# Recurrent layer with a mixture of experts: logits with the turned x stationary, high parts of late weights among the last groups, and the two ends of the recurrent part written out

## The chip, the cores and the metric

The kernel runs on one core of a Trainium2 chip. The metric is the time of one execution on the device in microseconds (us). Engines: PE is TensorE, which multiplies matrices; DVE is VectorE; ACT is ScalarE; POOL is GpSimd; SP is SyncE, which here only starts transfers. Each engine works through its own list of instructions in order, and the lists meet at semaphores.

## What is computed

The input x has 8 x 1024 tokens of width 256. Cut to what matters:

```python
xn = layernorm(x)                                   # 8192 tokens x 256
s  = recurrent(xn)
g  = silu(experts(xn))
out = x + s * g

def experts(x):                                     # 8 experts, 256 -> 512 -> 256, the best 2 of each token
    logits = x @ router_w.T                         # 8 a token
    top_vals, top_idx = top_k(logits, 2);  w = softmax(top_vals)
    y[e] = square(relu(x @ w1[e])) @ w2[e]
    return sum_k w[k] * y[top_idx[k]]

def recurrent(x):                                   # widths 256, 384, 512
    gate, v = split(rmsnorm(x, gamma1) @ W_in.T)
    v = causal_conv4(v) + conv_b
    forget, inp = split(v @ W_gates.T + b_gates)
    alpha = exp(-8 * softplus(forget_base) * sigmoid(forget))
    beta  = sqrt(1 - alpha**2 + 1e-6)
    h = scan(alpha, beta * sigmoid(inp) * v)        # h[t] = alpha[t] h[t-1] + in[t]
    x = x + (gelu(gate) * h) @ W_out.T
    gate2, v2 = split(rmsnorm(x, gamma2) @ W_grow.T)
    return x + (gelu(gate2) * v2) @ W_shrink.T
```

## The kernel before

It is written by hand, engine by engine; no scheduler moves anything. The order of an engine's instructions is that of its Python code, and loops that a Fori marks run on the chip. Three functions follow each other. All products of the second and third are made in fp32r from a high part (ACT's rounded copy) and a low part (DVE's or POOL's difference to it): hi x hi, lo x hi, hi x lo.

**`normalise_and_route`** (the profile's 0 to 155 us) walks over 16 groups of 512 tokens. A group: DVE takes statistics (L445, L449), ACT two square roots (`deviations`, L288 and L289), DVE the normalised rows (L463, in `finish`) and SP stores them; PE turns them (`transposes`, L368, eight blocks of 128 x 128 into xT_ps), ACT copies them to xT (L309). `logits` (L378) then holds rT, the turned router weights, still and moves 512 tokens of xT past it, so the logits come out turned, 8 rows of 512; ACT copies them to lgT (`copy_logits`, L294), and PE turns them back (`turn_logits`, L383) into lg_ps, whence DVE keeps them (`keep_logits`, L469). PE's order in the loop is transposes(g), logits(g-1), turn_logits(g-2). Beside it the experts' weights come in 16 pieces of 1024 columns: ACT makes the high part of each (`high_weights`, L298), POOL the low part (L279), from piece 2 on after the last group; the last BY_DVE = 4 low parts are DVE's, in the place loop. When the last logits are kept, DVE picks the best two experts of each token and works out slots (L518 to L554: compares, sums, and five casts or small integer operations, L549 to L553), and the place loop (107 to 152) sorts tokens into tiles of one expert each.

**`experts`** (155 to 662 us): 136 tiles of 128 slots, one every 3.5 us or so, in a ring of 8.

**`recurrent_and_mix`** (662 to 1432 us): 16 blocks of 512 tokens, B = 512, in `period(p, par)`. Period p holds the parts of several blocks: `s1` (W_in, one chunk into one bank of A_ps), `s2` (W_gates) of block p, `s3` (W_out, tokens into O_ps), `s4` (`turn`, L1105, turns the rows of the second norm into T_ps) of block p-1, `s5` (W_grow) and `s6` (W_shrink) of block p-2. ACT has the high parts, sigmoids, gelus, `decay` (alpha), `root` (beta), `squares` of the second norm; DVE the low parts (`low_v` L1501, `low_gv` L1578, `low_gh` L1563, `low` L1464), the convolution (`convolve` L1477, L1480), the scans (`recur`, L1549), `admit` (L1524), `multiply` (L1571), hawk adds (L1517), mlp adds (L1509) and the output chain (L1541, L1544). POOL makes the second norm's r2 with a power (L1660) and starts the eight indirect gathers of the experts' rows of a block (L1671).

Before the first period the recurrent weights must be turned, too: `prepare` turns 15 batches of 512 columns, 6 of them ahead of or among the first chunks of block 0 and the others inside period 0, all through the two banks of O_ps, with ACT's copy (L1347) and DVE's low part (L1439) of each; `rates` makes log_rate from forget_base by some twenty small DVE instructions (L1446 to L1457) in period 0. Only block 0 is at work in period 0; block 1 starts at its end. After block 15's `s2` three more periods, p = 16 to 18, drain the pipe by the same code, with the parts of absent blocks left out.

## Time and profile before

| | us |
|---|---|
| median of the runs | 1432.34 |
| lowest and highest of 3 | 1430.78, 1435.56 |
| the profiled execution's own time | 1434.37 |
| its span in the trace | 1432.5 |
| PE busy | 1281.6 (89% of the span) |
| DVE busy | 1069.7 (75%) |
| ACT busy | 850.4 (59%) |
| POOL busy | 380.7 (27%) |

The span is the time between the first and the last recorded instruction. The granted clock of PE is given in parts of full speed: 1.00 is its upper level, 0.50 its lower. An engine's busy time counts where it executes; what it waits for stands in brackets or in the table of waits. A row of the timeline with xN stands for N like instructions in a run, and its second number is the time from the start of the first to the end of the last.

### The profile page before, as it was taken

Reading aid. Unit: us, or ns where it says so; the run is one execution under the profiler, and the core shown is the slowest. Engines: PE = TensorE matmul, PEld = TensorE weight load, DVE = VectorE, ACT = ScalarE, POOL = GpSimd, SP = SyncE. Lnnn points to the kernel's source line nnn. Section 1 sums busy time; section 2 is a strip of 40 time slices with the busy share of each in tenths; the row PEclk is TensorE's granted clock in tenths of the full one; section 3 lists DMA queues with packets and bytes.
Section 4 is the critical chain, followed back from the end, with each engine's and each line's share of the span. In section 5 each row is a group of like instructions: output and inputs, shape, how many; then the busy total and the mean of one; then the engine's idle time right before and its main releaser. Section 6 shows DMA issues by size and latency. Waiting matters only on the chain. (4 is left out here: it accounts for less than half of the span.)

```text
span 1432.5 us, 27444 instructions
## 1 busy us (share of the span) xinstructions
PE 1281.6 (89%) x7522; PEld 1088.6 (76%) x7523; DVE 1069.7 (75%) x2269; ACT 850.4 (59%) x1721; POOL 380.7 (27%) x614
## 2 busy tenths in 40 slices
PE   5834599999999999997778999999999999999966
PEld 2402488888888888886567888888888888888865
DVE  7879656566665666564567898998899988898864
ACT  3549344444444444444477787777787777787743
POOL 1060533333333333310002221122221122221122
PEclk9965699999999999998889999999999999999998
DMA  7950152222222222211011122222122222121222
GB/s 235 293 177 0 56 166 89 73 70 73 73 73 70 73 73 73 70 56 52 30 45 37 37 85 68 85 89 64 55 82 68 84 88 60 57 82 55 70 74 74
DMA packets 95094, 115.80 MB, mean 81 GB/s; under 512 B 10808, under 2 KB 84288, under 8 KB 95040
## 3 DMA queue, kind: packets, MB, share of 16 engines
q1 hardware_dynamic: 82368, 80.52, 17.4%
q0 software_dynamic: 12672, 34.62, 8.3%
q8 instruction: 27, 0.44, 0.1%
q14 instruction: 27, 0.22, 0.0%
HBM read 80.50 MB, written 34.60 MB: 80 GB/s over the span
## 5 line engine op out<-in xcount | busy, mean ns | idle before, releaser
L795 ACT ACTIVATE h_hi<-hT_ps 128x256 fp32r<-128x256 f32 x272 | 89.8, 381 | 226.6 <-PE hT_ps L731 226.6
L836 DVE TENSOR_TENSOR h_lo<-hT_ps,h_hi 128x256 fp32r<-128x256 f32 x272 | 102.8, 419 | 109.9 <-ACT h_hi L795 109.9
L1660 POOL TENSOR_TENSOR r<-n,minus_half 128x4 f32<-128x4 f32 x16 | 16.7, 1045 | 579.8 <-ACT scaled L1355 579.8
L744 PE MATMUL y_ps<-w_hi,h_hi 128*128 x544 | 154.7, 284 | 1.1 <-DVE h_lo L836 1.0
L829 DVE TENSOR_TENSOR h<-h_ps,relu 128x512 f32<-128x512 f32 x136 | 94.0, 692 | 80.9 <-ACT relu L788 80.9
L746 PE MATMUL y_ps<-w_hi,h_lo 128*128 x544 | 153.6, 282 | 0.0
L745 PE MATMUL y_ps<-w_lo,h_hi 128*128 x544 | 153.5, 282 | 0.0
L1671 POOL DMA_INDIRECT shared<-y_rows,yidx x128 | 141.0, 1102 | 37.9 <-issue 37.9
L673 POOL DMA_INDIRECT xg<-xn_rows,idx x136 | 135.1, 994 | 22.1 <-issue 20.3
L1080 PE MATMUL A_ps<-v_hi,wa_hi 128*128 128x512 f32 x288 | 117.5, 408 | 14.4 <-DVE v_lo L1501 14.4
L720 PE MATMUL h_ps<-w_hi,x_hi 128*128 x272 | 110.2, 405 | 13.7 <-DVE h L829 12.5
L720 PE MATMUL h_ps<-w_hi,x_lo 128*128 x272 | 119.2, 438 | 0.0
L788 ACT ACTIVATE relu<-h_ps 128x512 f32<-128x512 f32 x136 | 81.4, 599 | 61.3 <-PE h_ps L720 60.8
L1082 PE MATMUL A_ps<-v_hi,wa_lo 128*128 128x512 f32 x288 | 115.3, 400 | 0.0
L1081 PE MATMUL A_ps<-v_lo,wa_hi 128*128 128x512 f32 x288 | 114.5, 397 | 0.0
L744 PEld LDWEIGHTS y_ps<-w_hi,h_hi 128*128 128x128 f32 x544 | 102.7, 189 | 15.3 <-issue 5.8
L1480 DVE SCALAR_TENSOR_TENSOR vc<-vraw,conv_w_sb,vc 128x512 f32<-128x512 f32 x144 | 108.2, 752 | 5.1
L720 PE MATMUL h_ps<-w_lo,x_hi 128*128 x272 | 108.6, 399 | 0.0
L1080 PE MATMUL A_ps<-x2T_hi,wa_hi 128*128 128x512 f32 x256 | 101.2, 395 | 5.6 <-DVE x2T_lo L1464 5.6
L745 PEld LDWEIGHTS y_ps<-w_lo,h_hi 128*128 128x128 f32 x544 | 103.1, 189 | 1.5
L746 PEld LDWEIGHTS y_ps<-w_hi,h_lo 128*128 128x128 f32 x544 | 103.2, 190 | 0.0
L1082 PE MATMUL A_ps<-x2T_hi,wa_lo 128*128 128x512 f32 x256 | 100.8, 394 | 0.0
(209 smaller groups left out, 3629.1 us busy)
## 6 DMA issues: line engine op xcount, KB each, us to landing
y_rows<-y_sb SPq DMA_DIRECT2D x136, 128.0 KB, 1.7
shared<-in_L_attn_x SPq DMA_DIRECT2D x32, 512.0 KB, 5.1
shared<-in_L_ffn_w SPq DMA_DIRECT2D x16, 512.0 KB, 5.0
xn_rows<-shared SPq DMA_DIRECT2D x16, 512.0 KB, 4.8
xn_t<-xn_rows SPq DMA_DIRECT2D x16, 512.0 KB, 5.5
shared<-xn_rows SPq DMA_DIRECT2D x16, 512.0 KB, 3.9
out<-shared SPq DMA_DIRECT2D x16, 512.0 KB, 4.5
xg<-xn_rows,idx POOLq DMA_INDIRECT x136, 2.8
```

The lines of the kernel that those rows point to most:

```text
L673: pool.indirect_dma_start(xg[n][:], None, xn_dram, bass.IndirectOffsetOnAxis(ap=idx[n][:], axis=0)).then_inc(gathered[n], 16)
L720: mm = pe.matmul(h_ps[:, n % 2, 0:H], x[:, n % 2, k * P:(k + 1) * P], w[:, ds(start + k * H, H)], start=(m == 0), stop=(m == 3 * KD - 1))
L744: pe.matmul(out, h_hi[:, n % 2, hs], w_hi[:, at], start=(k == 0), stop=False)
L745: pe.matmul(out, h_hi[:, n % 2, hs], w_lo[:, at], start=False, stop=False)
L746: mm = pe.matmul(out, h_lo[:, n % 2, hs], w_hi[:, at], start=False, stop=(k == KH - 1))
L829: dve.tensor_tensor(h2[:, n % 2], h_ps[:, n % 2, 0:H], relu[:, n % 2], ALU.mult).then_inc(h2_ready, 1)
L836: dve.tensor_tensor(h_lo[:, n % 2, half], hT_ps[:, part, 0:H // 2], h_hi[:, n % 2, half].bitcast(F32), ALU.subtract).then_inc(h_lo_ready, 1)
L1080: pe.matmul(out, lhs_hi, rhs_hi, start=first, stop=False)
L1081: pe.matmul(out, lhs_hi, rhs_lo, start=False, stop=False)
L1082: return pe.matmul(out, lhs_lo, rhs_hi, start=False, stop=last)
L1480: ch.link(dve.scalar_tensor_tensor(vc[:, c], vraw[:, c, k:k + B], t["conv_w"][:, c, k:k + 1], vc[:, c], ALU.mult, ALU.add))
L1671: pool.indirect_dma_start(dst[:, q], None, y_dram, bass.IndirectOffsetOnAxis(ap=yidx[:, n, q:q + 1], axis=0)).then_inc(y_in[n], 16)
```

## The change

**Logits.** The turned tokens become the stationary operand: for each of a group's four blocks of 128 tokens, two matmuls hold xT still and move the 8 columns of rT past it, and the logits come out as 128 tokens x 8 in lg_ps at once. `copy_logits` (ACT), lgT and `turn_logits` (PE) go. DVE keeps the logits of group g-2 where it kept those of g-3. A matmul of fp32 leaves two records in the trace (L378: 2 instructions of the program, 4 records), a transpose one.

**High parts.** ACT makes the high parts of pieces 2 and 3 after the xT copies of groups 14 and 15, and that of piece 4 before it copies the logits for the routing; before, all came after that copy. BY_DVE goes from 4 to 5.

**log_rate** is made in `experts`, its load first on SP there, its DVE instructions ahead of and among the first ring of tiles.

**The start of the recurrent part.** Periods 0 and 1 become one hand-written `first_period` for PE, ACT and DVE. The first four weight batches turn into the four banks of A_ps. Block 0's gate products are made input half first. Block 1's products of W_in stand between block 0's gate products, with its convolutions ahead of block 0's decay.

**The drain.** Periods 16 to 18 become hand-written `drain`s. `s6` of block 13 is cut behind its third quarter to let `s4` of block 14 in; the same for 14 and 15. Turned halves are signalled one by one. The last block's buffers are taken from tiles that are free by then (x2_last in vraw, mix in xn_t, gathers into vc and sigf), the last gathers are started ahead of r2, and the last `s6` goes by quarters into four banks, each waiting for one chunk of gv at a time, with one store of 128 KB for each quarter.

The diff, cut to its core:

```diff
-        BY_DVE = 4
+        BY_DVE = 5
...
-                    if not (first and j == 0):
-                        copy_logits(g - 1, (j + 1) % 2)
                     if first and j in (1, 2):
                         high_weights(j - 1, (w1_in, w2_in)[j - 1])
+                    if last and j >= 2:
+                        high_weights(j, late_in[j - 2])
...
-            copy_logits(NG - 1, 1)
+            high_weights(4, late_in[2])
             act.wait_ge(logits_copied, NG)
             act.activation(logit_ps, logit[:], ACT.Copy).then_inc(logit_turned, 1)
-            for m in range(2, 2 * E - BY_DVE):
+            for m in range(5, 2 * E - BY_DVE):
...
-
-                room(pe, lgT_ready, g)
-                room(pe, logits_copied, g - 2)
-                for k in range(KD):
-                    mm = pe.matmul(pf_ps[0:E, j, 0:GC], rT[:, k], xT[:, j, k], start=(k == 0), stop=(k == KD - 1))
-                mm.then_inc(lgT_psum, 1)
-
-            def turn_logits(g, j):
+                room(pe, logits_copied, g - 1)
                 for q in range(GROUP):
-                    tr = pe.transpose(lg_ps[:, j, q * E:(q + 1) * E], lgT[:, j, q * P:(q + 1) * P], ident[0:E, 0:E])
-                tr.then_inc(lg_psum, 1)
+                    for k in range(KD):
+                        mm = pe.matmul(lg_ps[:, j, q * E:(q + 1) * E], xT[:, j, k, q * P:(q + 1) * P], rT[:, k],
+                                       start=(k == 0), stop=(k == KD - 1))
+                mm.then_inc(lg_psum, 1)
...
             for n in range(RING):
                 step(n, n, 0)
+                if n in (1, 2, 3, 4, 5):
+                    rates_terms(((9,), (7,), (5,), (3,), (1,))[n - 1])
+                elif n == 6:
+                    rates_end()
...
+        def turned_weights(n):
+            return A_ps[:, n] if n < 4 else O_ps[:, n % 2]
...
+        x2_last = vraw[:].rearrange("p c b -> p (c b)")[:, 0:GROUP * D].rearrange("p (q d) -> p q d", d=D)
+        mix_before = gate[:, 0, 0:KD].rearrange("p k (h d) -> p (k h) d", d=D)
+        x_last_t, x_before_t = as_rows(alpha), as_rows(inj)
+        ya_last, yb_last = as_rows(vc), as_rows(sigf)
+        mix_last = xn_t
...
+        def last_bank(q):
+            return (O_ps[:, 0], O_ps[:, 1], T_ps[:, 0], T_ps[:, 1])[q][:, 0:D]
...
+            def drain():
+                sp.wait_ge(conv_done, KV * NB)
+                sp.dma_start(x2_last, rows(xn_dram, L)).then_inc(x2_in[1], 16)
+                sp.wait_ge(out_done, M - 1)
+                sp.dma_start(x_t[:], rows(x, M - 1)).then_inc(x_in, 16)
+                sp.wait_ge(scan_done, KV * NB)
+                sp.dma_start(x_before_t, rows(x, M)).then_inc(x_last[0], 16)
+                sp.dma_start(x_last_t, rows(x, L)).then_inc(x_last[1], 16)
+                sp.wait_ge(out_done, M)
+                sp.dma_start(rows(out, M - 1), mix[:]).then_inc(out_stored, 16)
+                sp.wait_ge(out_done, M + 1)
+                sp.dma_start(rows(out, M), mix_before).then_inc(out_stored, 16)
+                for q in range(GROUP):
+                    sp.wait_ge(last_ready, q + 1)
+                    sp.dma_start(rows(out, L)[:, q], mix_last[:, q]).then_inc(out_stored, 16)
...
-                tr.then_inc(done, 1)
+                    if each or k == KD - 1:
+                        tr.then_inc(done, 1)
...
-                    room(pe, w_lo_ready, n - 1)
+                    if n >= 6:
+                        pe.wait_ge(w_lo_ready, n - 1)
...
+                if isinstance(p, int) and p == L:
+                    s6(p - 2, range(0, 3))
+                    s4(p - 1)
+                    s6(p - 2, [3])
+                else:
+                    s6(p - 2)
+                    s4(p - 1)
+
+            def drain():
+                s5(M)
+                s3(L)
+                s6(M, range(0, 3))
+                s4(L)
+                s6(M, [3])
+                s5(L)
+
+                at, cols, chunks = plan["shrink"]
+                for q in range(GROUP):
+                    for k in range(chunks):
+                        pe.wait_ge(gv_lo_ready, KG * L + k + 1)
+                        w = slice(at + k * cols, at + (k + 1) * cols)
+                        a = slice(q * P, (q + 1) * P)
+                        mm = product(last_bank(q), gv_hi[:, k, a], gv_lo[:, k, a],
+                                     w_hi[:, w], w_lo[:, w], k == 0, k == chunks - 1)
+                    mm.then_inc(last_mlp, 1)
...
+                prepare(range(0, 6))
+                turn_x(0)
+                prepare([6])
+                pe.wait_ge(w_lo_ready, IN)
+                pe.wait_ge(x_lo_ready, 1)
+                for n in range(KV):
+                    input_chunk(0, n)
+                prepare([7])
                 turn_x(1)
...
+                pe.wait_ge(w_lo_ready, 4)
+                input_chunk(0, 3)
+                pe.wait_ge(v_copied, 1)
+                input_chunk(0, 4)
+                pe.wait_ge(v_copied, 2)
+                input_chunk(0, 5)
+                prepare([8, 9])
+
+                pe.wait_ge(x_lo_ready, 2)
+                pe.wait_ge(gate_done, 2)
+                input_chunk(1, 0)
+                pe.wait_ge(w_lo_ready, GATES)
+                pe.wait_ge(v_lo_ready, KV)
+                pe.wait_ge(v_copied, 3)
+                gates_chunk(0)
+                pe.wait_ge(gate_done, 3)
+                input_chunk(1, 1)
+                gates_chunk(1)
+                pe.wait_ge(sig_done, 1)
+                input_chunk(1, 2)
+                pe.wait_ge(v_copied, 4)
+                gates_chunk(2)
+                prepare([10, 11])
+                pe.wait_ge(v_copied, 5)
+                gates_chunk(3)
+                pe.wait_ge(v_copied, 6)
+                gates_chunk(4)
+                pe.wait_ge(sig_done, 2)
+                gates_chunk(5)
+                prepare([12, 13])
+                pe.wait_ge(sig_done, 6)
+                input_chunk(1, 3)
+                input_chunk(1, 4)
+                prepare([14])
+                input_chunk(1, 5)
+
+                s2(1, range(0, 4))
+                turn_x(2)
+                s2(1, range(4, 2 * KV))
+                s1(2, range(0, KV))
+                s3(0)
...
+            def drain():
+                low_x2_last(M, M)
+                add_mlp(M - 1, 1)
+                admit(L)
+                scan_last(0)
+                scan_last(1)
+                multiply(M, 0)
+                scan_last(2)
...
+                for n in range(2):
+                    dve.wait_ge(hawk_done, 2 * L + n + 1)
+                    xs = flat(x2_last[:, 2 * n:2 * n + 2])
+                    dve.tensor_tensor(xs, O_ps[:, n], xs, ALU.add).then_inc(hawk_added, 1)
...
+                scale_x2(L, x2_last)
+                weighed_sum(M, ya, yb)
+                low_x2_last(L, M + KD)
+                weighed_sum(L, ya_last, yb_last)
+                dve.wait_ge(out_mult, M)
+                dve.wait_ge(x_in, 16 * M)
+                dve.tensor_tensor(mix[:], mix[:], x_t[:], ALU.add).then_inc(out_done, 1)
+                add_mlp(M, 0)
+                multiply(L, 0)
+
...
+                dve.wait_ge(sg_ready, L + 1)
+                dve.tensor_tensor(mix_last[:], mix_last[:], ya_last, ALU.mult).then_inc(gated, 1)
...
+                for q in range(GROUP):
+                    dve.wait_ge(last_mlp, q + 1)
+                    ch.link(dve.tensor_tensor(mix_last[:, q], last_bank(q), mix_last[:, q], ALU.mult))
+                    dve.tensor_tensor(mix_last[:, q], mix_last[:, q], x2_last[:, q], ALU.add).then_inc(last_ready, 1)
...
-                input_gate(0)
+                prepare([8, 9])
+                input_gate(0, [0])
+                convolve(1, 1, 0)
+                input_gate(0, [1])
+                convolve(1, 1, 1)
+                input_gate(0, [2])
+                prepare([10, 11])
+                convolve(1, 1, 2)
+                for c in range(KV):
+                    low_v(1, c)
+                prepare(range(12, 15))
                 one_minus(0)
-                convolve(1, 1, 0)
-                convolve(1, 1, 1)
...
+            def gather_last():
+                pool.wait_ge(xg1_ready, KV * NB)
+                pool.wait_ge(alpha_ready, KV * NB)
+                for n in range(2):
+                    pool.wait_ge(y_in[n], 16 * GROUP * L)
+                pool.tensor_copy(yidx[:], t["slots"][:, :, ds(GROUP * L, GROUP)]).then_inc(yidx_ready, 1)
+                pool.wait_ge(yidx_ready, NB)
...
+                for n, dst in enumerate((ya_last, yb_last)):
+                    for q in range(GROUP):
+                        pool.indirect_dma_start(dst[:, q], None, y_dram,
+                                                bass.IndirectOffsetOnAxis(ap=yidx[:, n, q:q + 1], axis=0)
+                                                ).then_inc(y_in[n], 16)
+
+            def drain():
+                gather_last()
+                pool.wait_ge(n2_ready, NB)
+                pool.tensor_tensor(r2[:], n2[:], minus_half[:], ALU.pow).then_inc(r2_ready, 1)
```

Where the instructions stand, first for PE in the loop over the groups. Before:

```order
L368 MATMUL xT_ps<-ident,shared 128x128 x8
L64 REGISTER_ALU
L378 MATMUL pf_ps<-xT,rT 8x512 x2
L383 MATMUL lg_ps<-ident,lgT 128x8 x4
L363 REGISTER_ALU
L368 MATMUL xT_ps<-ident,shared 128x128 x8
```

PE in the same loop, after:

```order
L361 MATMUL xT_ps<-ident,shared 128x128 x8
L64 REGISTER_ALU
L370 MATMUL lg_ps<-rT,xT 128x8 x8
L356 REGISTER_ALU
L361 MATMUL xT_ps<-ident,shared 128x128 x8
```

Two wide matmuls and four small transposes have become eight matmuls of 8 columns.

ACT at the last two groups, before (lgT is the copy of the turned logits):

```order
L309 ACTIVATE xT<-xT_ps 128x512 x2
L294 ACTIVATE lgT<-pf_ps 8x512
L309 ACTIVATE xT<-xT_ps 128x512 x2
L294 ACTIVATE lgT<-pf_ps 8x512 x2
L324 ACTIVATE xT_ps<-logit 128x512
L298 ACTIVATE w_hi<-shared 128x1024 x10
```

ACT at the last two groups, after:

```order
L302 ACTIVATE xT<-xT_ps 128x512 x2
L291 ACTIVATE w_hi<-shared 128x1024
L302 ACTIVATE xT<-xT_ps 128x512 x2
L291 ACTIVATE w_hi<-shared 128x1024 x2
L317 ACTIVATE xT_ps<-logit 128x512
L291 ACTIVATE w_hi<-shared 128x1024 x6
```

Three of the high parts now stand ahead of the copy for the routing.

ACT at the recurrent start, before (wa_hi is the high part of the turned weights, vraw the raw v, gate the gelu, sigf and inj the two halves of the gates):

```order
L1277 ACTIVATE gate<-A_ps 128x512 x3
L1283 ACTIVATE v_hi<-vc 128x512 x3
L1257 ACTIVATE scaled<-xn_t,r 128x256 x4
L1347 ACTIVATE wa_hi<-O_ps 128x512 x2
L1314 ACT_TABLE_LOAD
L1314 ACTIVATE sigf<-A_ps,b_gates_sb 128x512
```

ACT at the same place, after:

```order
L1553 ACTIVATE gate<-A_ps 128x512
L1396 ACTIVATE v_hi<-vc 128x512
L1553 ACTIVATE gate<-A_ps 128x512 x2
L1361 ACTIVATE xT_hi<-T_ps,gamma_sb 128x512 x2
L1396 ACTIVATE v_hi<-vc 128x512
L1458 ACTIVATE wa_hi<-O_ps 128x512 x2
L1384 ACTIVATE vraw<-A_ps 128x512
L1370 ACTIVATE scaled<-xn_t,r 128x256 x4
L1560 ACT_TABLE_LOAD
L1560 ACTIVATE inj<-A_ps,b_gates_sb 128x512
L1384 ACTIVATE vraw<-A_ps 128x512
L1560 ACTIVATE inj<-A_ps,b_gates_sb 128x512
```

Block 1's xT_hi and vraw have come ahead of and among block 0's sigmoids, whose input half now comes first.

POOL at the end of the program, before (r is r2, the last gather writes leased memory):

```order
L1671 DMA shared<-y_rows,yidx 128x256 x8
L1660 TENSOR_TENSOR r<-n,minus_half 128x4
L1666 COPY yidx<-slots 128x8
L1668 TENSOR_TENSOR spare<-minus_half 1x1
L1671 DMA shared<-y_rows,yidx 128x256 x8
```

POOL at the end of the program, after:

```order
L1956 COPY yidx<-slots 128x8
L1958 TENSOR_TENSOR spare<-minus_half 1x1
L1961 DMA vc<-y_rows,yidx 128x256 x4
L1961 DMA sigf<-y_rows,yidx 128x256 x4
L1968 TENSOR_TENSOR r<-n,minus_half 128x4
```

The eight gathers have passed the power of the last block.

## Rows read from the trace of the kernel before

**Rows 1.** Windows: stretch, its length, busy us (records) of PE, PEld, DVE, ACT, POOL; PE clock; DMA share; GB/s.

```profile
107.00:152.00 45.00, 19.60 (x128) 11.52 (x128) 44.10 (x199) 40.38 (x102) 0.00 (x0) 0.50 0.00 0
662.00:763.00 101.00, 71.06 (x320) 57.22 (x321) 60.34 (x122) 60.48 (x105) 2.28 (x4) 0.85 0.12 38
1361.00:1433.00 72.00, 46.80 (x249) 40.38 (x248) 42.06 (x64) 28.15 (x49) 18.12 (x22) 0.87 0.24 74
```

**Rows 2.** Timeline of PE, groups of the first part: start, length, instruction, [idle before].

```profile
27.02 1.97 PE L368 MATMUL xT_ps<-ident,shared 128*128 128x128 f32 x8 [4.22 <-DVE shared L463]
28.92 3.58 PE L378 MATMUL pf_ps<-xT,rT 128*8 128x512 f32 x4
...
45.60 0.41 PE L383 MATMUL lg_ps<-ident,lgT 8*128 8x8 f32 x4
```

**Rows 3.** Timeline of ACT and DVE in groups 3 and 4.

```profile
19.66 0.59 ACT L294 ACTIVATE lgT<-pf_ps 8x512 f32<-8x512 f32 x1 [1.88 <-PE pf_ps L378]
...
21.51 0.18 DVE L455 RECIPROCAL rstd<-std 128x4 f32<-128x4 f32 x1 [1.84 <-ACT sv L289]
...
23.58 3.39 DVE L463 TENSOR_SCALAR shared<-shared,mv,rstd 128x256 f32<-128x256 f32 x4
```

**Rows 4.** Timeline of DVE, two groups in the loop and the last but one.

```profile
50.45 1.39 DVE L445 BATCH_NORM_STATS2 bn<-shared 128x6 f32<-128x256 f32 x4
...
54.13 1.39 DVE L445 BATCH_NORM_STATS2 bn<-shared 128x6 f32<-128x256 f32 x4
...
71.22 1.38 DVE L463 TENSOR_SCALAR shared<-shared,mv,rstd 128x256 f32<-128x256 f32 x4 [0.77 <-DMA xn_rows<-shared]
```

**Rows 5.** Windows, stretches in which PE's clock is at its lower level.

```profile
70.20:73.50 3.30, 3.30 (x10) 1.75 (x11) 1.70 (x7) 1.08 (x2) 0.00 (x0) 0.50 1.08 368
670.50:674.20 3.70, 3.63 (x16) 3.27 (x16) 0.32 (x1) 1.64 (x4) 0.00 (x0) 0.50 0.44 142
734.00:738.90 4.90, 4.90 (x12) 3.84 (x13) 4.90 (x6) 0.68 (x3) 0.00 (x0) 0.50 0.00 0
```

**Rows 6.** Timeline of DVE and POOL from the last logits to the place loop.

```profile
81.56 0.19 DVE L469 COPY logit<-lg_ps 128x32 f32<-128x32 f32 x1 [0.56 <-PE lg_ps L383]
...
98.11 1.64 DVE L549 CAST slots<-slot_f 128x128 uint32<-128x128 f32 x1
...
104.37 2.26 DVE L552 CAST a_f<-a_i 128x128 f32<-128x128 int32 x1
106.56 0.21 DVE L553 CAST b_f<-b_i 128x128 f32<-128x128 int32 x1
...
83.44 23.10 POOL L279 TENSOR_TENSOR w_lo<-shared,w_hi 128x1024 fp32r<-128x1024 f32 x10 [56.94 <-ACT w_hi L298]
```

**Rows 7.** Waits of PE in 662 to 763: us in total, times, longest.

```profile
PE A_ps L1080 <- DVE v_lo L1501: 14.4, 2, 8.1
PE T_ps L1105 <- DVE scaled L1642: 4.7, 1, 4.7
PE O_ps L1113 <- DVE wa_lo L1439: 4.2, 4, 2.3
```

**Rows 8.** Waits of PE in 1361 to 1433: us in total, times, longest.

```profile
PE A_ps L1080 <- DVE x2T_lo L1464: 5.6, 2, 2.8
PE O_ps L1080 <- DVE gv_lo L1578: 4.4, 1, 4.4
PE O_ps L1080 <- DVE shared L1517: 3.7, 1, 3.7
PE O_ps L1080 <- DVE gh_lo L1563: 3.1, 1, 3.1
```

**Rows 9.** Timeline of ACT, POOL and DVE in the drain.

```profile
1391.37 1.28 ACT L1388 ACT_TABLE_LOAD   x1 [4.53 <-DMA out<-shared]
...
1395.40 1.04 POOL L1660 TENSOR_TENSOR r<-n,minus_half 128x4 f32<-128x4 f32 x1 [21.91 <-ACT scaled L1355]
...
1427.97 1.22 DVE L1544 TENSOR_TENSOR shared<-shared 128x1024 f32<-128x1024 f32 x1
```

More of the change, by code:

```diff
@@ L1048, in run @@
                 chain.end_turn(NB // 2 - 4, per_turn)
-            for p in range(NB - 2, NB + 3):
+            for p in range(NB - 2, NB):
                 period(p, p % 2)
+            drain()
         @block.sync
@@ L1241, in _ @@
+            run(pe, period, drain, first_period=first_period)
         @block.scalar
@@ L1424, in _ @@
-            act.activation(ex[:], absf[:], ACT.Exp, scale=-1.0).then_inc(exp_ready, 1)
-            run(act, period, first_period=first_period)
+                high_x(2)
+                gates(1, range(2, 2 * KV))
+                high_gh(0)
+                decay(1)
+                copy_v(2)
+                squares(0, 0)
+                root(1)
+            run(act, period, drain, first_period=first_period)
         @block.vector
@@ L1626, in period @@
                 low_gv(b, 3)
-                if real(p - 1) and not draining(p):
-                    recur(p - 1, 1 - par)
+                if real(p - 1):
+                    scans(p - 1, 1 - par)
+                    gated_states(p - 1, 1 - par)
                     low_gh(p - 1)
```

390 lines of the change are left out of this document (248 added, 142 removed).

## Prediction

> **What bounds the kernel now.** I read the table of windows by stage first. Four stages come out: groups and routing to 152 us, experts to 662, the recurrent part's start to 763, its steady periods, and the drain from 1361. In the steady periods and among the experts the diff moves nothing but small DVE work, so what can be won lies in the three other stretches. PE is busy for 71.06 of 101.00 us at the start, at a mean clock of 0.85, and for 46.80 of 72.00 in the drain at 0.87 [rows 1]: in both it stands waiting and then runs its next work at the lower clock. The tables of PE's waits name whom it waits for: DVE's low halves of v for 14.4 us at the start [rows 7], and four links between 3 and 6 us each in the drain [rows 8]. The timeline of the first part shows DVE as the pacemaker there (a group every 54.13 - 50.45 = 3.68 us [rows 4]), then a chain on DVE alone to the place loop [rows 6].
>
> **Logits.** Removed per group: one ACT copy of lgT, PE's wide records and four small transposes. What a group costs PE after the change: eight transposes, 28.92 - 27.02 = 1.90 us at the lower clock and about half, 1.0, at the upper [rows 2]; and 16 records of 8 columns. Such records do not stand in the trace; the nearest is L383, which also loads 128 columns and moves 8: 0.41 us for four, 0.10 each at the upper clock [rows 2]. The floor is 0.09 (its starts lie closer than its length), the ceiling 0.24, a whole transpose at the lower clock (1.90 / 8). I take 0.14 at the lower clock, between the 0.10 and its double: 16 x 0.14 = 2.2. A group then costs 1.90 + 2.2 + 0.1 of gaps = 4.2 us at the lower clock, and 1.0 + 1.6 = 2.6 at the upper, where DVE's 3.68 would go on bounding it.
>
> Which clock? The place loop runs x4 narrow matmuls with a pause, PE busy 19.60 of 45.00, and the clock stays at 0.50 for all of it [rows 1]. A group of 2.6 in 3.68 with only a third of it transposes looks more like that than like now. Against it, the clock rose at 674.2 behind 3.7 us in which PE did nothing but transposes [rows 5], and a PE that is the bound at the lower clock never pauses. I take the lower clock as the likelier by a little. The Trainium skill, "TensorE: Matmul & The Clock Gate", Part 4: PE-mode transpose, says that the full clock does not engage for transposes, which do not count as busy in the same way. By that rule the lower clock would be nearly sure, and the sum would be the one below. The trace disagrees for pure transposes: 0.50 up to 674.2 and 1.00 behind it.
>
> At the head of this part ACT is late now: the square roots for group 3 come behind the lgT copy of 19.66, DVE waits 1.84 for them, and its normalisation then takes 3.39 against 1.38 usually, beside a POOL low part [rows 3, 4]. Replayed, without these copies transposes(4) start at 27.6 instead of 32.8: -5.2. Eleven groups at 4.2 then bring transposes(15) to 73.8 and the last logits, which are kept at 81.56 now [rows 6], to 80.4. **Term: -1.2**. Ends: 3.75 a group gives -6, 5.7 (the ceiling) gives +15.
>
> **High parts.** POOL's ten low parts run from 83.44 to 106.54, and four of DVE's five casts, 98.11 to 106.56, take 1.64 to 2.38 each while the fifth, with POOL done, takes 0.21 [rows 6]. Now three high parts come ahead of the routing, POOL has nine pieces of 2.31 left from about 74, and is done at some 96.5; the casts start at 98.1 - 1.2 = 96.9. Four casts of 0.3 instead of 8.45: **-7.2**; if POOL is still in one of them, -5. The fifth piece for DVE costs the place loop one more subtraction, 1.1. The Trainium skill, "SBUF — State Buffer", Who interferes with whom, has an exclusive lock on the port pair of DVE and GpSimd for which the loser blocks fully, for casts and tensor_scalar; the 2.26 beside 0.21 agrees.
>
> **log_rate.** Some twenty small DVE instructions go among the experts' first tiles; over the whole span DVE is busy for 75%, PE for 89%, so I cost them at 0, at most 0.2. Their place at the start is in the next term.
>
> **Start.** PE's work stays the same; waits go. (a) Block 1's low halves of v: the wait of 8.1 [rows 7] goes, since its convolutions now run beside block 0's gate products; -8.1. (b) With it goes the restart at the lower clock: 12 records in 4.90, 0.41 each, against 0.23 [rows 5]: -2.1. (c) The longest wait for a low weight half, 2.3 [rows 7], lies behind log_rate's chain and goes, with the low clock after it, 1.5: -3.8. (d) Four weight batches through A_ps need no bank given back: block 0's first product comes 1.3 earlier. (e) The wait for block 0's own low halves, 14.4 - 8.1 = 6.3, stays as long, for its chain of copy, three convolutions and low parts is still serial. What is late next: squares, POOL's power, the scaling: 4.7 now [rows 7], and I get some 6 us, since PE comes to it sooner. Sum: -8.1 - 2.1 - 3.8 - 1.3 = **-15.3**; turned into times, block 0's s4 starts at 747.5 instead of 762.8. Ends: -18 if the last wait stays at 4.7, -10 if half of (a) comes back as waits among the interleaved chunks, in which ACT changes tables more often.
>
> **Drain.** Step by step. s4(14) is covered by the last quarter of s6(13) and its halves are signalled singly: s5(14) starts at 1365.6, -1.1, and without the pause of 2.8 [rows 8] it keeps the upper clock: its end -2.8. The scans no longer stand behind a product that waits for a gelu; of the 3.1 for gh_lo [rows 8] 1.3 stay: s3(15) at 1377.8, -4.9. s6(14) does not wait for the hawk adds of block 15 by halves (3.7 [rows 8]) but runs its quarters beside squares and power. r2 now stands behind eight gathers, which start when the gathers of block 14 have landed, 1376.4, and take 11.0: r2 at 1388.5 instead of 1396.4 (the power from 1395.40 [rows 9]); one us of this is the gathers'. ACT's wait of 4.53 for the store of the output [rows 9] goes, for the mix has its own buffer. s4(15) at 1389.8, -8.0; s5(15) with the upper clock ends at 1403.8, -10.3. The last s6 waits per chunk: of the 4.4 for gv_lo [rows 8] 1.5 stay, its end is 1410.7, -14.7. Behind it now stand an add, two passes over 1024 columns (the second 1.22 from 1427.97 [rows 9]) and a store of 512 KB; after it two of 256 columns and a store of 128 KB: -2.3. **Term: -17.0**. Ends: -20 without the gathers' us and with no pause for gv_lo, -12 if each of the five restarts keeps a us.
>
> **Sum.** -1.2 - 7.2 + 1.1 - 15.3 - 17.0 = -39.6. The profiled execution took 1434.4 (span 1432.5), and 1394.8 comes of it; it lies 2.0 above the median of the runs, so against that median: 1432.3 - 39.6 = **1393**.
>
> **Rivals.**
> 1. Forecast, 1393; its own range by the ends above 1386 to 1401. Chance 0.43.
> 2. The clock of the first part stays high. Then DVE bounds the groups at 3.68, and behind DVE the load of the last rows (0.77 at group 15 [rows 4]); the last logits come at about 73, -8.5 instead of -1.2, and the casts with POOL still at work give 1 back: 1393 - 7.3 + 1 = 1387, down to 1380 with the ends' best. For it: rows 5. Chance 0.27.
> 3. The two ends give a third less (new waits between hand-interleaved chunks, ACT's table loads, DVE's order): 32 x 0.33 = +11: 1404. Chance 0.18.
> 4. POOL is not done when the casts start, and each waits for one low part: +6, 1399. Chance 0.06; it lies in the forecast's range.
> 5. The other side: stationary loads of 128 columns and their short matmuls don't overlap. Place: L370 of the after. A 512-column record at the upper clock costs half of 3.58 / 4 [rows 2], 0.45; at that price a group is 1.9 + 16 x 0.45 = 9.1, and 14 groups x (9.1 - 3.68) = +76; with the other terms, -38.4, that gives 1470. It turns slower from (38.4 / 14 + 3.68 - 1.9) / 16 = 0.28 us a record, above the dearest transpose of 0.24. Against it: L383's 0.10. Chance 0.03.
> 6. The change doesn't take: the ends' waits come back elsewhere and the first part is neutral, 1430. Chance 0.03.
>
> The range holds 1, 2 and 4 and most of 3: 1380 to 1406. About 0.3% (4 us) is what a measurement can tell from no change: faster 0.94, same 0.03, slower 0.03.
>
> **What would show it.** In the profile after: PE's clock between 33 and 80 us, at 0.5 or at 1.0, tells 1 from 2; the length of the 16 records, 2.2 us a group, tells 5. The last logits copy at 80.4; the second to fourth cast 0.3 each, and POOL's first-part run ended before them. The wait of 8.1 gone from PE's table, s4(0) at 15 us earlier relative to the start of the recurrent part, with 6 us of waiting for the scaling. In the drain s5(14) without the low clock, the power of block 15 right behind the eighth gather, and 7 us less between s5(15)'s end and the end of the span. The steady periods, 763 to 1361, should differ by under 1 us. The prediction is wrong if the first part's group is above 5, or if the interleaved start keeps a wait over 5 us other than the two named.

## The result, and the profile after

| | us |
|---|---|
| before, median (4 runs) | 1432.39 |
| changed, median (4 runs; 1409.33 to 1413.37) | 1410.28 |
| ratio of changed to before, 95% interval | 0.9847 (0.9824 to 0.9870) |
| profiled execution of the changed kernel | 1409.78, its span 1408.0 |
| forecast and its range | 1393, 1380 to 1406 |

The change makes the kernel faster by 22 us, where 39 were forecast, and the time lies above the range. Ratios, here and below, leave out executions more than 1.5% above the fastest of the same kernel.

The table of windows of the changed kernel by the stages of [rows 1] (stretch, its length, busy us of PE, PEld, DVE, ACT, POOL, clock, DMA share, GB/s), with the loop over the groups added as a stretch of its own:

```profile
0.00:82.00 82.00, 69.64 (x333) 69.19 (x334) 59.59 (x272) 23.26 (x64) 6.23 (x18) 1.00 0.77 248
107.00:152.00 45.00, 16.87 (x112) 10.08 (x112) 44.69 (x189) 38.38 (x96) 2.26 (x1) 1.00 0.00 0
662.00:763.00 101.00, 79.23 (x390) 65.01 (x389) 66.75 (x119) 69.31 (x117) 10.49 (x11) 0.92 0.16 51
...
30.00:84.00 54.00, 54.00 (x260) 54.00 (x260) 35.55 (x166) 15.65 (x43) 0.04 (x1) 1.00 0.76 244
```

In the loop PE is busy for all of 54.00 us, and so is its weight load: PE never waits, and DVE, busy for 35.55, does. The column for the clock is of no use there: it says 1.00 although the instructions last as long as at 0.50. The timeline of PE for one group of the changed kernel, and the start of the next:

```profile
39.77 1.95 PE L361 MATMUL xT_ps<-ident,shared 128*128 128x128 f32 x8
41.51 3.42 PE L370 MATMUL lg_ps<-rT,xT 128*128 128x8 f32 x16
44.78 1.95 PE L361 MATMUL xT_ps<-ident,shared 128*128 128x128 f32 x8
```

Eight transposes last 1.95, as the 1.97 of the group of [rows 2], which stood at the lower clock, and not 1.09 as at the upper (an example of that stands at 1352.90 below). (In experiment 5 the column follows a recorded change, and shows 0.50 beside the same 1.95 and 3.42.) A group is 44.78 - 39.77 = 5.01 us, 1.74 of transposes and 3.27 for 16 records: **0.204 a record**, where I had taken 0.14. By the prediction's own sign, a group above 5, that is a miss, if by a hair.

The timeline of DVE and POOL behind it, against [rows 6]:

```profile
93.50 0.19 DVE L452 COPY logit<-lg_ps 128x32 f32<-128x32 f32 x1 [3.22 <-PE lg_ps L370]
...
110.00 0.23 DVE L531 CAST slots<-slot_f 128x128 uint32<-128x128 f32 x1
...
110.66 0.23 DVE L534 CAST a_f<-a_i 128x128 f32<-128x128 int32 x1
...
160.53 0.30 DVE L585 TENSOR_TENSOR token_of_slot<-wk 128x136 uint32<-128x136 f32 x1
...
95.38 13.88 POOL L277 TENSOR_TENSOR w_lo<-shared,w_hi 128x1024 fp32r<-128x1024 f32 x6 [1.74 <-ACT w_hi L291]
```

The last logits are kept at 93.50 instead of 81.56. POOL is done at 95.38 + 13.88 = 109.26, 0.7 us ahead of the first of these casts, and they take 0.23 instead of 2.26. The list of tokens comes at 160.53, before at 155.13.

The start of the recurrent part: the largest waits of PE in 658 to 763 (us in total, times, longest), and the timeline of PE at its first instruction and at s4 of blocks 0 and 14:

```profile
PE T_ps L1160 <- DVE scaled L1758: 5.9, 1, 5.9
PE A_ps L1135 <- DVE xT_lo L1629: 4.6, 2, 2.7
PE T_ps L1160 <- ACT scaled L1370: 3.3, 1, 3.3
```

```profile
670.11 1.94 PE L1170 MATMUL A_ps<-ident,shared 128*128 128x128 f32 x16 [2.91 <-PEq L600]
...
752.10 1.97 PE L1160 MATMUL T_ps<-ident,scaled 128*128 128x128 f32 x8 [5.89 <-DVE scaled L1758]
...
1352.90 1.09 PE L1160 MATMUL T_ps<-ident,scaled 128*128 128x128 f32 x8 [2.61 <-DVE scaled L1758]
```

The waits for v_lo, 14.4 us in [rows 7], are gone from the list. The drain: the largest waits of PE in 1350 to 1408, and the timeline of POOL, ACT and PE.

```profile
PE T_ps L1160 <- DVE scaled L1758: 6.6, 2, 4.0
PE O_ps L1135 <- DVE gh_lo L1730: 1.2, 1, 1.2
PE O_ps L1135 <- DVE gv_lo L1745: 1.0, 2, 0.8
```

```profile
1367.48 0.83 POOL L1956 COPY yidx<-slots 128x8 uint32<-128x8 uint32 x1 [3.25 <-DMA shared<-y_rows,yidx]
...
1374.24 0.40 ACT L1471 ACTIVATE scaled<-vraw 128x256 f32<-128x256 f32 x1
...
1379.30 1.06 POOL L1968 TENSOR_TENSOR r<-n,minus_half 128x4 f32<-128x4 f32 x1
...
1381.59 1.81 PE L1160 MATMUL T_ps<-ident,scaled 128*128 128x128 f32 x8 [3.98 <-DVE scaled L1758]
```

Of the four links of [rows 8] (16.8 us in all) some 3 us are left; a wait for the scaling, 4.0 us, has come in their place.

Where the 24.5 us between the spans (1432.5 and 1408.0) come from, by the same marks in both timelines. The timelines of DVE and PE before have these marks for the list of tokens, PE's first instruction in the recurrent part, and s4 of blocks 0 and 14:

```profile
155.13 0.30 DVE L603 TENSOR_TENSOR token_of_slot<-wk 128x136 uint32<-128x136 f32 x1
...
664.68 1.94 PE L1113 MATMUL O_ps<-ident,shared 128*128 128x128 f32 x8 [2.91 <-PEq L618]
...
762.76 1.74 PE L1105 MATMUL T_ps<-ident,scaled 128*128 128x128 f32 x8 [4.66 <-DVE scaled L1642]
...
1362.80 1.09 PE L1105 MATMUL T_ps<-ident,scaled 128*128 128x128 f32 x8 [1.25 <-DVE scaled L1642]
```

| stretch | before | after | difference | forecast |
|---|---|---|---|---|
| start to last logits | 81.56 | 93.50 | +11.9 | -1.2 |
| to the list of tokens | 73.57 | 67.03 | -6.5 | -6.1 |
| to the first instruction of the recurrent part | 509.55 | 509.58 | 0.0 | 0 |
| to s4 of block 0 | 98.08 | 81.99 | -16.1 | -15.3 |
| to s4 of block 14 | 600.04 | 600.80 | +0.8 | 0 |
| to the end | 69.70 | 55.10 | -14.6 | -17.0 |
| sum | | | -24.5 | -39.6 |

Each row compares one profile with one profile. How far it can be trusted, the later profiles of kernels with the new ends tell (11 of them): from the list of tokens to the recurrent part they take 509.4 to 512.1, from there to s4 of block 0 80.8 to 84.0, and to s4 of block 14 599.9 to 601.3. So differences of up to some 3 us in one row can be spread.

### The profile page after: what moved, and what is told of

It is laid out like the page before. It is cut to its first block, busy times and chain, and to the rows that moved or that the text cites. A ratio compares the mean times of both kernels' runs of the same rounds, so it can differ in the third digit from the quotient of the medians.

```text
span 1408.0 us, 27637 instructions
## 1 busy us (share of the span) xinstructions
PE 1292.8 (92%) x7650; PEld 1134.7 (81%) x7651; DVE 1063.3 (76%) x2276; ACT 840.8 (60%) x1705; POOL 380.4 (27%) x613
## 4 chain that ended last, share of the span: by engine, by line
issue 34%; POOL 10%; PE 3%; DVE 2%; ACT 1%; DMA 1%; POOLq 0%; DVEq 0%; ACTq 0%
POOL shared L1947 9%; PE A_ps L1135 1%; PE A_ps L1137 1%; PE A_ps L1136 1%; DVE vc L1645 0%; DMA shared<-y_rows,yidx 0%; DMA xn_t<-xn_rows 0%; DVE xT_lo L1629 0%; POOL vc L1961 0%; PE T_ps L1160 0%; POOL sigf L1961 0%; DVE beta_h L1714 0%; POOL spare L1944 0%; POOL yidx L1942 0%; ACT xT_hi L1361 0%
## 5 line engine op out<-in xcount | busy, mean ns | idle before, releaser
L1947 POOL DMA_INDIRECT shared<-y_rows,yidx x120 | 133.9, 1116 | 35.6 <-issue 35.6
L1136 PE MATMUL A_ps<-x2T_lo,wa_hi 128*128 128x512 f32 x256 | 99.6, 389 | 0.0
```

The costliest lines, as they stand in the source:

```text
L1136: pe.matmul(out, lhs_hi, rhs_lo, start=False, stop=False)
L1947: pool.indirect_dma_start(dst[:, q], None, y_dram, bass.IndirectOffsetOnAxis(ap=yidx[:, n, q:q + 1], axis=0)).then_inc(y_in[n], 16)
```

## The experiments

My theory after the result: the first part is worth +12 us and not -1, since transposes and matmuls of 8 columns leave PE at its lower clock, and there a narrow record costs 0.204 us. The rivals: the loss lies elsewhere, or the clock has another cause. A second question is the drain, where the power for the last block's r2 stands behind eight gathers.

### 1. The old logits in the changed kernel

```diff
-                for q in range(GROUP):
-                    for k in range(KD):
-                        mm = pe.matmul(lg_ps[:, j, q * E:(q + 1) * E], xT[:, j, k, q * P:(q + 1) * P], rT[:, k], ...
-                mm.then_inc(lg_psum, 1)
+                for k in range(KD):
+                    mm = pe.matmul(pf_ps[0:E, j, 0:GC], rT[:, k], xT[:, j, k], start=(k == 0), stop=(k == KD - 1))
+                mm.then_inc(lgT_psum, 1)
...
+                    turn_logits(g - 2, j)
...
+                        copy_logits(g - 1, (j + 1) % 2)
```

> The changed kernel with its logits made in the old way again (rT stationary, copy to lgT by ACT, turned back by PE); the earlier high parts, the fifth low part for DVE and both ends stay. Theory A (the lost time is the new logits': 16 records of 0.205 us at PE's lower clock make a group of 5.01 us, and put the last kept logits at 93.5 instead of 81.6): groups of 3.7 us again, last logits at 81 to 82, POOL's early low parts done before the casts at 98, casts of 0.2 us each, and 1410.3 - 12 = about 1398 us. Rival B (the casts are only quick in the changed kernel because the routing starts 12 us later there): POOL is still at work at 98, four casts of some 2 us, 1405 us. Rival C (the loss lies elsewhere): 1410 us.

Measured: 1399.73 us (1399.09 to 1402.35), 0.9782 of before (0.9758 to 0.9807). POOL's last early run ends at 95.8 and the casts stand at 96.57 with 0.23 each, in the timeline of DVE and POOL:

```profile
79.10 0.19 DVE L471 COPY logit<-lg_ps 128x32 f32<-128x32 f32 x1 [0.56 <-PE lg_ps L385]
...
96.57 0.23 DVE L551 CAST slots<-slot_f 128x128 uint32<-128x128 f32 x1
...
79.62 16.19 POOL L279 TENSOR_TENSOR w_lo<-shared,w_hi 128x1024 fp32r<-128x1024 f32 x7 [0.26 <-ACT w_hi L298]
```

The change without its logits is 10.5 us faster than with them. B falls: the early high parts are enough without the 12 us of delay, though POOL is done only 0.8 us ahead of the casts.

### 2. The new logits alone in the kernel before

```diff
-                    turn_logits(g - 2, j)
...
-                        copy_logits(g - 1, (j + 1) % 2)
...
+                for q in range(GROUP):
+                    for k in range(KD):
+                        mm = pe.matmul(lg_ps[:, j, q * E:(q + 1) * E], xT[:, j, k, q * P:(q + 1) * P], rT[:, k], ...
```

> The kernel before with the new logits alone: xT stationary, no lgT copy, no turning back, kept a group earlier. High parts, BY_DVE = 4, log_rate, start and drain are as before. Theory A (the new logits cost 12 us, since PE stays at its lower clock and a group takes 5.01 us): last logits at 93.5, POOL still begins its ten low parts behind them, so the casts stay slow: 1432 + 12 = 1444 us. Rival B (some of the 12 us is hidden or given back by the routing): 1436 to 1440 us. Rival C (my forecast's term, -1.2): 1431 us.

Measured: 1446.73 us (1443.57 to 1448.30) against 1433.81 of before on that chip, 1.0094 (1.0059 to 1.0128). This one part alone makes the kernel slower by 13 us; its last logits are kept at 93.01. Experiments 1 and 2 put the loss on the logits from both sides.

### 3. Half of the narrow records

```diff
-                    for k in range(KD):
+                    for k in range(1):
                         mm = pe.matmul(lg_ps[:, j, q * E:(q + 1) * E], xT[:, j, k, q * P:(q + 1) * P], rT[:, k],
```

> The changed kernel with half of its narrow matmuls: 4 instead of 8 a group, 8 records instead of 16. It leaves out the second half of the contraction of the logits, so tokens go to other experts. Theory A (each record of a stationary load and 8 columns costs 0.205 at the lower clock, and PE is the bound): 1.74 + 8 x 0.205 = 3.4 us of PE in a group, below DVE's 3.7; last logits at 75 to 78, total 1392 to 1396 us. Rival B (what lasts 3.27 us in a group is a fixed wait, not the records): groups stay at 5.0 us, 1410 us.

The kernel leaves out half of the sum behind each logit. Measured, in a single execution: 1394.71 us; the last logits are kept at 72.92. PE's timeline in a late group:

```profile
64.39 1.97 PE L361 MATMUL xT_ps<-ident,shared 128*128 128x128 f32 x8 [1.59 <-DVE shared L446]
66.15 1.72 PE L370 MATMUL lg_ps<-rT,xT 128*128 128x8 f32 x8
67.72 1.95 PE L361 MATMUL xT_ps<-ident,shared 128*128 128x128 f32 x8
```

Eight records take 67.72 - 66.15 = 1.57, 0.196 each, and PE waits for DVE again. The records are what costs, each by itself; without half of them the last logits come 20.6 us earlier, and this one execution is 16 us shorter.

### 4. A wide matmul more in each group

```diff
+                pe.matmul(pf_ps[0:E, j, 0:GC], rT[:, 0], xT[:, j, 0], start=True, stop=True)
                 for q in range(GROUP):
                     for k in range(KD):
```

> The changed kernel with one extra matmul of 512 columns a group (2 records, result unused) ahead of the 16 narrow records. Theory A (transposes and matmuls of 8 columns leave PE at its lower clock though it never pauses; a wide matmul in each group raises it, as in the kernel before): eight transposes in about 1.0 us, 16 narrow records at 0.10, a group 1.0 + 0.9 + 1.6 = 3.6 us, so DVE bounds the groups at 3.7; last logits at 75 to 82, total 1392 to 1400 us, faster although PE does more. Rival B (something else than wide work holds the clock down, or the narrow records cost 0.2 us at either clock): a group 5.01 + 1.8 = 6.8 us, last logits near 121, total about 1437 us.

Measured: 1404.79 us, 0.9812 of before (0.9788 to 0.9836), with executions at 1394.06, 1403.29, 1404.79, 1406.09 and 1413.34. So by time theory A's 1392 to 1400 was missed by four of five, and B's 1437 by far. In the profile, that of the fastest, the timeline of PE:

```profile
14.43 1.94 PE L361 MATMUL xT_ps<-ident,shared 128*128 128x128 f32 x8 [2.85 <-DVE shared L447]
16.29 1.84 PE L368 MATMUL pf_ps<-xT,rT 128*8 128x512 f32 x2
18.07 1.95 PE L371 MATMUL lg_ps<-rT,xT 128*128 128x8 f32 x16
19.87 1.07 PE L361 MATMUL xT_ps<-ident,shared 128*128 128x128 f32 x8
20.88 1.02 PE L368 MATMUL pf_ps<-xT,rT 128*8 128x512 f32 x2
21.83 1.95 PE L371 MATMUL lg_ps<-rT,xT 128*128 128x8 f32 x16
23.64 1.07 PE L361 MATMUL xT_ps<-ident,shared 128*128 128x128 f32 x8
...
74.45 1.02 PE L368 MATMUL pf_ps<-xT,rT 128*8 128x512 f32 x2
75.40 3.07 PE L371 MATMUL lg_ps<-rT,xT 128*128 128x8 f32 x16
```

Behind the first wide matmul the transposes shorten from 1.94 to 1.07, and 16 records take 1.80 (0.113 each), in the changed kernel 3.27. A group takes 23.64 - 19.87 = 3.77 us with more work in it than one of 5.01. The last logits are kept at 78.51. So the clock was the cause of the long groups, and one matmul a group whose result nobody uses went with its rise. In the three kernels with such a matmul (here, experiments 5 and 8) the clock rises in the first part; in the profiles of the changed kernel (twice), of experiments 2 and 3 and of the changed kernel with the power moved (experiment 6) the instructions keep the length of the lower clock. What exactly raises it is not shown. Nor does the wide matmul hold the clock safely: the last 16 records here take 3.07, the clock falling again inside them at 76.0, right behind a wide matmul and with PE busy without a break since 66.83. I had priced the narrow record at the upper clock at 0.10, a tenth too low. Why some executions are 10 us and more longer is open: only the fastest was profiled, and the mean clock of all five is alike (0.960 to 0.964; 0.992 stands for the changed kernel, whose clock shows no change in the first part), which speaks against a clock that never rose in the others.

### 5. The wide matmul in the first three groups only

```diff
+                if isinstance(g, int) and g < 4:
+                    pe.matmul(pf_ps[0:E, j, 0:GC], rT[:, 0], xT[:, j, 0], start=True, stop=True)
```

(The loop's later groups have no number when the program is built, so only groups 0 to 2 get it.)

> The changed kernel with the extra wide matmul in the first three groups only; from group 3 on PE has transposes and narrow matmuls alone. Theory A (the clock is a matter of the work that goes on: transposes and narrow matmuls don't keep it up): the clock rises near 18 us and falls again after group 3, groups of 5.01 us from there, last logits at 89 to 92, total about 1407 us. Theory B (transposes and narrow matmuls keep a clock that is up, so the first three groups decide): groups at DVE's 3.7 us throughout, last logits at 75 to 80, total about 1395 us.

Measured, in a single execution: 1415.22 us, where theory A had about 1407. The timeline of PE behind the last wide matmul, and a window over later groups:

```profile
32.42 2.18 PE L372 MATMUL lg_ps<-rT,xT 128*128 128x8 f32 x16
34.46 1.07 PE L361 MATMUL xT_ps<-ident,shared 128*128 128x128 f32 x8
35.36 2.53 PE L372 MATMUL lg_ps<-rT,xT 128*128 128x8 f32 x16
37.74 1.95 PE L361 MATMUL xT_ps<-ident,shared 128*128 128x128 f32 x8
39.48 3.42 PE L372 MATMUL lg_ps<-rT,xT 128*128 128x8 f32 x16
```

```profile
30.00:60.00 30.00, 30.00 (x153) 27.96 (x152) 22.83 (x110) 8.39 (x25) 0.00 (x0) 0.61 0.67 212
60.00:84.00 24.00, 24.00 (x116) 24.00 (x117) 14.64 (x68) 6.59 (x20) 0.00 (x0) 0.50 0.82 262
```

The clock rises inside the records from 32.42 and falls again inside those from 35.36, with PE busy for 30.00 of 30.00 us. It rose 15 us later than in experiment 4 (near 33 instead of 18), although PE's instructions up to 18 are the same in both, and I have no explanation for that. The wide matmuls' own cost at the lower clock then puts the last logits at 96.49, 3.0 us behind the changed kernel's. B falls, in this one profile: once up, the clock does not stay up over such work.

### 6. The changed kernel again, and the power behind the fifth gather

> The changed kernel itself, as a control on the chip of the next runs. All theories: about 1410 us; its spread tells how far two profiles of like code lie apart in the experts' stage, which I left out of every sum.

Measured: 1411.79 us (1411.60 to 1412.19), on another chip than the first runs.

```diff
                 for n, dst in enumerate((ya_last, yb_last)):
                     for q in range(GROUP):
+                        if GROUP * n + q == 5:
+                            pool.wait_ge(n2_ready, NB)
+                            pool.tensor_tensor(r2[:], n2[:], minus_half[:], ALU.pow).then_inc(r2_ready, 1)
```

> The changed kernel with POOL's power of the last block's r2 moved from behind all eight gathers to behind the fifth. Theory A (in the drain the power waits for POOL: squares are ready at 1374.8, the eighth gather ends at 1379.3): power at 1375.9 or so, s4 of the last block 3 us earlier, 1410.3 - 3 = 1407 us. Rival B (the last three gathers, now 1 us later, or DVE's order take its place): 1410 us. Rival C: the power is not on the path, 1410 us with s4 3 us earlier and a longer wait behind it.

Measured: 1411.27 us (1410.36 to 1411.96), no gain: by time this is rival B's or C's. The profile disagreed with that: from s4 of block 14 (1356.93) to the end of the span (1409.0) it was 52.1 us against 55.1, but that s4 came 4.0 us later than in the first profile of the changed kernel. The list of tokens was ready at 160.42, as there, and s4 of block 0 came at 755.77 instead of 752.10: nearly all of it lies in stretches that the edit doesn't touch, and it is their spread that hides the gain. The same edit with the old logits, first alone and then beside its partner on one chip:

> Old logits with the early high parts (1399.7 us in the first such run) and POOL's power behind the fifth gather. Theory A (the power behind all gathers holds up the last block's s4 by 3 us, most of which reaches the end): 1397 us, s4 of the last block to the end of the span as long as now, the block's s4 2 to 3 us earlier. Rival B (the gathers' later landing takes its place through DVE's weighed sum and ACT's sigmoid): 1399.7 us.

Measured: 1399.19 us (1397.76 to 1400.53), against 1399.73 in experiment 1, on another chip: by time rival B's again.

> The changed kernel with the old logits again, as the partner of the next run on one chip. All theories: 1399 to 1400 us.

Measured: 1400.24 us (1396.53 to 1402.55).

> Old logits, and POOL's power behind the fifth gather, beside its partner on one chip. Theory A (the gathers ahead of the power cost 2 to 3 us at the end of the span; in the profiles the time from the last but one s4 to the end was 52.1 against 55.1 us): 2 to 3 us below the partner. Rival B (no difference in time: the two single medians so far are 1399.7 and 1399.2): within 1 us of it.

Measured: 1398.48 us (1393.98 to 1398.87), 1.8 us below its partner; the partner's executions spread over 6 us, so by time alone this is a likely gain, not a sure one. The two timelines of PE at s4 of the last block, first with the power behind all gathers:

```profile
1374.26 1.09 PE L1180 MATMUL T_ps<-ident,scaled 128*128 128x128 f32 x8 [4.13 <-DVE scaled L1778]
```

and with the power behind the fifth:

```profile
1369.45 1.09 PE L1180 MATMUL T_ps<-ident,scaled 128*128 128x128 f32 x8 [0.56 <-DVE scaled L1778]
```

The wait falls from 4.13 to 0.56. At the end of the span less of it arrives: from s4 of block 14 it is 1400.6 - 1345.89 = 54.7 and 1396.5 - 1344.62 = 51.9 us, 2.8 less, for PE then waits 1.4 instead of 0.8 for the low half of gv. This part is firmer than the times: from s4 of block 14 to the end of the span, all eight profiles of the new drain with the power behind the gathers take 54.7 to 56.4, and all four with it behind the fifth 51.9 to 52.2. Why so little of the 3 us shows in the times of whole executions stays open.

### 7. Both ends alone

```diff
-        BY_DVE = 5
+        BY_DVE = 4
...
-                    if last and j >= 2:
-                        high_weights(j, late_in[j - 2])
```

This is the kernel of experiment 1 with the order of the high parts of before as well.

> The kernel before with log_rate's move, the new start and the new drain alone: old logits, old order of the high parts, BY_DVE = 4. Theory A (start 16 us, drain 14.6 us by the trace of the changed kernel): 1432.4 - 30.6 = 1402 us, less what the steady part gave back (0.8), 1403 us. My forecast's terms, 15.3 + 17.0: 1400 us. Against the partner with the early high parts it is slower by 6 to 7 us if these parts are worth what the forecast says (7.2 less 1.1): then 1406 us. The two cannot both hold; the result tells which term gives.

Measured: 1404.10 us (1402.39 to 1408.46), 0.9803 of before on its chip (0.9783 to 0.9823): 29.4 us for the two ends with log_rate's move, against 30.7 - 0.8 = 29.9 by the trace and 32.3 by the forecast. Against the paired run of experiment 6 (1400.24) the early high parts are worth 3.9 us by time. The timelines of DVE, first of this kernel:

```profile
78.58 0.19 DVE L468 COPY logit<-lg_ps 128x32 f32<-128x32 f32 x1 [0.56 <-PE lg_ps L382]
...
101.40 2.26 DVE L551 CAST a_f<-a_i 128x128 f32<-128x128 int32 x1
...
152.17 0.30 DVE L602 TENSOR_TENSOR token_of_slot<-wk 128x136 uint32<-128x136 f32 x1
```

then of its partner with the early high parts:

```profile
81.28 0.19 DVE L471 COPY logit<-lg_ps 128x32 f32<-128x32 f32 x1 [0.56 <-PE lg_ps L385]
...
99.39 0.23 DVE L554 CAST a_f<-a_i 128x128 f32<-128x128 int32 x1
...
149.27 0.30 DVE L605 TENSOR_TENSOR token_of_slot<-wk 128x136 uint32<-128x136 f32 x1
```

From the last logits to the list of tokens it is 73.59 and 67.99: -5.6, near the forecast's -6.1. By time it is 3.9. The last logits themselves come at 79.1, 80.2, 80.9 and 81.3 in four profiles of the one code, and at 78.6 and 81.6 in two of the other; this spread, whose cause is open, is larger than the difference between the two figures.

### 8. The fastest version

The changed kernel with the wide matmul of experiment 4 and the power of experiment 6.

> The changed kernel with an extra wide matmul in each group and the power behind the fifth gather. Theory A (the clock is up in each execution, and groups are DVE's): 1390 to 1397 us. Rival B (the first such run, whose executions lie between 1394 and 1413 us, spreads because the clock comes up in some executions only): a like spread here, and the profile shows either groups of 3.8 or of 6.8 us.

Measured: 1394.68 us, ratio to before 0.9736 (0.9711 to 0.9762); five of its six executions run from 1391.67 to 1402.87; the sixth, 1413.66, is not in the ratio, and nothing shows that it differs in kind from the long ones of experiment 4. By its ratio it is 38 us below before and 16 below the changed kernel; against the changed kernel with the power moved alone (1411.27) the wide matmul brings some 17. Its profile, at 1393.24, has groups of 3.8 us. The spread of experiment 4 is there again, and its cause open.

## Why the prediction was wrong

- **Logits: wrong, and with it the total.** The step that failed is "I take 0.14 at the lower clock, between the 0.10 and its double". The lower clock was forecast rightly, against rival 2. But a record costs 0.204 there (the changed kernel) and 0.113 at the upper (experiment 4): the double of the 0.10 it was read from, not a middle. With 0.204 a group is 5.01 instead of 4.2. So transposes(4) start at 29.74 (forecast 27.6), eleven groups bring transposes(15) to 84.89 (73.8), and the last logits come 8.6 behind that (6.6): 2.1 + 9.0 + 2.0 = 13.1. The term is +11.9 instead of -1.2, 13.1 of the 15.1 us by which the sum was off. My ceiling of 0.24 a record gave +15 for this term and so held the truth; the range did not carry it. I had cut it at a third less from the ends (rival 3, 1404), although the term's own upper end alone put 16 us on the forecast. No row stood behind the middle value: the narrow record was read at the upper clock, and the transposes beside it doubled at the lower one (1.0 to 1.9).
- **Rule on transposes.** The Trainium skill, "TensorE: Matmul & The Clock Gate", Part 4: PE-mode transpose, says that the full clock does not engage for transposes. The changed kernel agrees, as its clock stayed low over transposes with narrow matmuls (eight transposes in 1.95); the rise behind transposes alone at 674.2 [rows 5] does not. The rule pointed at the right case, and I gave it less weight than it earned here.
- **Rival 2** (clock stays high, 1387) did not happen in the changed kernel. Experiment 4 made it happen: its profile at 1394.06 has groups of 3.77, with a wide matmul in each. Rival 5 (the narrow records cost more than any row shows) has its sign right and its size far off: at 0.204 it stays below the 0.28 from which it would have turned the whole change, but it does turn this part, +13 us alone (experiment 2).
- **High parts: right by the traces.** -6.5 with the fifth piece against -6.1, and -5.6 in experiment 7, where the times give 3.9; the casts at 0.23. Rival 4 fell, but narrowly: POOL is done 0.7 us ahead of the casts in the changed kernel and 0.8 in experiment 1; the forecast had 0.4. In the changed kernel both come some 13 us later than forecast, with the logits.
- **log_rate: nothing against it.** 0.0 in the experts' stage in this pair, where the other profiles lie up to 2.5 above.
- **Start: right in sum, -16.1 against -15.3, and wrong in its parts.** Part (e) said that block 0's wait for its low halves of v, 6.3, stays. It is gone: block 1's chunk and the weight batches stand in it. Part (d) said 1.3 earlier for block 0's first product. That is at 681.12, 11.0 behind the first instruction, before 10.7: PE waits 3.3 for ACT's scaling, and ACT for the load of xn_t. Waits that no term held took back what (e) gave: 4.6 for xT_lo after 1.1, and 2.3 for gh_lo. That the sum fits is in part luck. The wait for the scaled second norm is 5.9, forecast "some 6". In the steady part 0.8 are given back.
- **Drain: right in kind, the term mis-sized, -14.6 against -17.0.** Counted from s4 of block 14 and set against before, s3 of block 15 comes at 1378.2 (forecast 1377.8), but r2 at 1390.3 (1388.5) and that block's s4 at 1391.5 (1389.8). The failed link is the start of the last gathers: they wait 3.25 us for the landing of the gathers before, and begin at 1368.74, which is 1378.6 in before's time, not 1376.4. While they run, ACT has the squares ready at 1374.8 and POOL takes them up at 1379.30: the step "one us of this is the gathers'" should have read over 4. Behind it PE's clock fell over the pause of 3.98 (eight transposes in 1.81, not 1.09), for which the forecast had no term; s5(15) ends at 1406.5 by before's time (forecast 1403.8). Experiment 6 takes most of the wait away and gets 2.8 in the paired profiles, 1.8 in the paired times. From s5(15)'s end to the end of the span it is 6.8 less (forecast 7), and from the last product to the end of the span 4.4 after 6.6: -2.3, as forecast.
- **Chances.** Faster was right; 0.43 lay on a case whose clock was right and whose size was not.

## What to carry to other kernels

An estimate between two bounds needs a row that it is nearest to, and where the price scales with PE's clock, take the double of the upper-clock row and not a middle. Count a change from a wide moving operand to a wide stationary one as a change of the clock too: fewer columns a record can leave PE busy all the time, at half speed, with no wait in any table; one spare wide matmul a group was then cheaper than none (1394.68 against 1411.27 us, with the same drain). Compare the parts of a large change one by one between common marks: here one part that costs 12 us hid behind three that bring 37.

## What the runs showed that I had not expected

- PE's clock fell in the middle of unbroken work: in experiment 5 PE is busy for 30.00 of 30.00 us and the column goes to 0.50 in the stretch. Experiments 4 and 8 have such a fall too, at 76.0 and 75.0, in the last narrow records, though a wide matmul stands right ahead of them. All falls in the kernel before come with a pause of PE.
- The column of the clock says 1.00 over the whole first part of the changed kernel, with instructions of the length they have at 0.50. The length of a known instruction (eight transposes in 1.09 or in 1.95) is the better witness.
- A matmul with 128 columns to load and 8 to move costs 0.204 us a record at the lower clock and 0.113 at the upper, and scales with the clock as a wide one does.
